# Two graph networks on one core: where VectorE's scalings and residual additions stand among its bias additions

## The chip, the cores and the metric

The kernel runs on one core of a Trainium2 chip. The metric is the device time of one execution in microseconds (us); less is better. Engines go by their names in the profile: PE (TensorE, matmuls), PEld (its weight loads), DVE (VectorE), ACT (ScalarE), POOL (GpSimd) and SP (SyncE, which issues the DMAs).

## What is computed

Two graph networks, one behind the other, over 128 graphs of 64 nodes with 384 features in fp32; each has two layers, and each result is added to its input and normalised. The change is in the second network. Cut to what matters:

```python
def layer(h, params):
    wl, b_l, ws, b_s, wr, b_r, g, beta = params
    u = jnp.einsum('bid,bjd->bij', h, h) / temper
    a = jax.nn.softmax(u, axis=-1)
    delta = a * adjacency_matrix
    attn = delta / (jnp.sum(delta, axis=-1, keepdims=True) + 1e-10)
    hl = h @ wl.T + b_l
    hs = h @ ws.T + b_s
    hr = h @ wr.T + b_r
    diag_a = jnp.diagonal(attn, axis1=1, axis2=2)
    ctx = jnp.einsum('bij,bjd->bid', attn * upper, hl) + diag_a[..., None] * hs \
        + jnp.einsum('bij,bjd->bid', attn * lower, hr)
    mean = ctx.mean(-1, keepdims=True)
    var = ctx.var(-1, keepdims=True)
    o = (ctx - mean) / jnp.sqrt(var + LN_EPS) * g + beta
    return (jax.nn.relu(o), None)
...
x = _layernorm(x + _L0_gnn_ref(x, adj, ...), axis=-1)
x = _layernorm(x + _L1_gnn_ref(x, adj, ...), axis=-1)
```

## The kernel before

The 8192 rows (nodes) are cut into 16 groups of 512, a group into four tiles of 128 rows. A step handles a pair of groups (g = 0, 1) through both layers (l = 0, 1), so it has four instances, k = 2l + g, and there are eight steps. The first and the last step are written out, the six between are a loop. All engines run their own instruction lists and meet at semaphores; the order within each list is written by hand.

The second network (`network1`) begins near 943 us of the span. In an instance TensorE makes twelve projections (L998), nine matmuls each: for each tile t an upper, a lower and a self one, called up0, low0, self0, up1 and so on here. Each goes into its own PSUM bank of a ring of six. Between up3 and low3 stands the head of the next instance: three transposes of its tiles (L960) and, where that instance is of the first layer (in k = 0 and k = 3), a transpose of the adjacency (L947) ahead of them, each in a bank of the same ring. Behind self3 come the parts of the next scores (L970), and the combines of the four tiles (L1010), again in ring banks, with the next scores (L979, L982) among them. A job may start when the job six places before it in the ring has been drained by VectorE; the drains are counted, so they come in the order of the jobs.

VectorE drains a projection by its bias addition (`add_bias`, L1263): up and low into `HB` (the profile writes n_hb), self into `HS` (n_hs). ScalarE then rounds `HB` to a high part (L1076) and POOL subtracts to get the low part (L1148), for up and low of each tile. POOL has other work: L1157 at an instance's start, L1161, the power of the variance, the masks.

What ends an instance k - 1 runs within instance k on VectorE. `statistics` sums the combines (L1288, L1289), takes mean and variance and ends with four L1304. In the next instance, `finish` scales the four tiles of the output (L1317, called S0 to S3 here); if the layer was the second one it also takes the relu and adds the group's input X (L1325, called R0 to R3). So S0 to S3 run in every instance, R0 to R3 in k = 0 (for group 1 of the step before) and k = 3 (for group 0). `finish` is called between low0 and self0. After self1 come `mask_exp` (L1272), up2, low2, self2, `diagonal` (L1277), up3, the head's drains (L1232, L1241 or L1243), low3, self3, `final_statistics` of R's output, the row maxima of the next scores (L1250), and `statistics` of this instance. The calls in `body`, before:

```python
add_bias(it, l, g, 0, (UPPER, LOWER))
before, ended = it if k else it - 1, None
if k or not first:
    ended = finish(it, before, *divmod((k - 1) % INST, PAIR))
add_bias(it, l, g, 0, (SELF,))
add_bias(it, l, g, 1)
mask_exp(it, l, g)
add_bias(it, l, g, 2)
```

Of the kernel before, what the change touches and what calls it, by code (L numbers as in the profile page):

```python
# [15 lines left out]
LAYERS = 2  # L16
P = 128
KC = D // P
GT = 4
GROUPS = GRAPHS * NODES // (GT * P)  # L20
PAIR = 2
STEPS = GROUPS // PAIR
INST = LAYERS * PAIR
# [49 lines left out]
def following(k):  # L73

    return divmod((k + 1) % INST, PAIR)
# [723 lines left out]
def network1(nc, core, x, adj, b_upper, b_self, b_lower, ln_w, ln_b, out):  # L799
# [7 lines left out]
    UPPER, LOWER, SELF = range(3)  # L807
# [20 lines left out]
    with ctx:  # L828
# [3 lines left out]
        def sem(name):  # L832
            return ctx.enter_context(nc.semaphore("n1_" + name))
# [29 lines left out]
        x_in, a_in = [core.next_x_in, sem("x_in1")], [core.next_a_in, sem("a_in1")]  # L863
# [7 lines left out]
        var_ready, sd_ready, o_ready, var2_ready, rs_ready, nb_ready, o_out = (  # L871
            sem(n) for n in ("var_ready", "sd_ready", "o_ready", "var2_ready", "rs_ready", "nb_ready", "o_out"))
# [329 lines left out]
        def _(dve):  # L1202
# [10 lines left out]
            count = [0]  # L1213

            def step(ins):

                count[0] += 1
                ins.then_inc(v_done, 1)
                return count[0]

            def own(it, k):
                dve.wait_ge(v_done, it * V_STEPS + k)

            def full(name, it):

                dve.wait_ge(bank_full, jobs.done(name, it))
                return bank[jobs.bank_of[name]]

            def masks(it, g):
                if not (isinstance(it, int) and it == 0 and g == 0):  # L1230
                    dve.wait_ge(a_free[1 - g], it + g)
                dve.tensor_copy(flat(AT[:, :, :]), full(("A", 0, g, 0), it - (g == 0))[:, :]).then_inc(drained, 1)  # L1232
# [12 lines left out]
            def maxima(it, l, g):  # L1245


                n = it * INST + (l * PAIR + g)
                dve.wait_ge(u_full, n + 1)
                dve.tensor_reduce(MX[:, :], high, AX.X, ALU.max).then_inc(mx_done, 1)  # L1250
                dve.wait_ge(mx_done, n + 1)
                dve.tensor_scalar(NT[:, :], MX[:, :], -TEMPER, None, ALU.mult).then_inc(bias_ready, 1)

            def add_bias(it, l, g, t, which=(UPPER, LOWER, SELF)):
                n = it * INST + (l * PAIR + g)
                for m in which:
                    ps = full(("R", l, g, (t, m)), it)
                    if m == SELF:
                        dst = HS[:, t, :]
                    else:  # L1260
                        dve.wait_ge(hl_lo, n * (2 * GT) + (2 * t + m + 1))
                        dst = HB[:, (2 * t + m) % SLOTS, :]
                    dve.tensor_tensor(dst, ps[:, 0:D], bias[:, l, m], ALU.add).then_inc(drained, 1)  # L1263

            def mask_exp(it, l, g):
                n = it * INST + (l * PAIR + g)
                if l == 0:
                    dve.wait_ge(a_free[g], it + 1)
                dve.wait_ge(p_lo, n + 1)
                dve.wait_ge(et_full, n + 1)  # L1270
                for side in (UPPER, LOWER):
                    ins = dve.tensor_tensor(EM[:, side], high, AM[g][:, side], ALU.mult)  # L1272
                ins.then_inc(em_done, 1)

            def diagonal(it, l, g):
                dve.wait_ge(es_done, it * INST + (l * PAIR + g + 2))
                dve.tensor_reduce(DG[:, :], ES[:, :, :], AX.X, ALU.add).then_inc(dg_done, 1)  # L1277
# [27 lines left out]
                                                   ALU.subtract, ALU.mult)  # L1305
                step(ins)

            def finish(now, it, l, g):


                if l == LAYERS - 1:
                    dve.wait_ge(x_in[g], (it + 1) * 16)
                own(now, count[0])
                dve.wait_ge(sd_ready, it * INST + (l * PAIR + g + 1))
                s = {}
                for t in range(GT):
                    ins = dve.scalar_tensor_tensor(O[g][:, t, :], O[g][:, t, :], FC[:, t:t + 1], beta[:, l, :], ALU.mult, ALU.add)  # L1317
                    if l == LAYERS - 1:
                        s[t] = step(ins)
                if l < LAYERS - 1:  # L1320
                    ins.then_inc(o_ready, 1)
                    return
                for t in range(GT):
                    own(now, s[t])
                    ins = dve.scalar_tensor_tensor(O[g][:, t, :], O[g][:, t, :], 0.0, X[g][:, t, :], ALU.max, ALU.add)  # L1325
                    if t == GT - 1:
                        ins.then_inc(x_free[g], 1)
                    else:
                        s[t] = step(ins)
                return s  # L1330

            def final_statistics(now, it, g, s):
                for t in range(GT):
# [12 lines left out]
            def minus_mean(it, g):  # L1346

                dve.wait_ge(rs_ready, it * PAIR + (g + 1))
                dve.scalar_tensor_tensor(NB[g][:, :], MV2[:, :, 0], -1.0, RS[g][:, :], ALU.mult, ALU.mult).then_inc(nb_ready, 1)

            def body(it, first=False, last=False):
                count[0] = V_RESIDUAL if first else 0
                for k in range(INST):
                    l, g = divmod(k, PAIR)
                    ahead = (it + (k == INST - 1), *following(k))
                    on = not (last and k == INST - 1)
                    add_bias(it, l, g, 0, (UPPER, LOWER))
                    before, ended = it if k else it - 1, None
                    if k or not first:
                        ended = finish(it, before, *divmod((k - 1) % INST, PAIR))  # L1360
                    add_bias(it, l, g, 0, (SELF,))
                    add_bias(it, l, g, 1)
                    mask_exp(it, l, g)
                    add_bias(it, l, g, 2)
                    diagonal(it, l, g)
                    add_bias(it, l, g, 3, (UPPER,))
                    if on:
                        if ahead[1] == 0:
                            masks(ahead[0], ahead[2])
                        split_t(*ahead)  # L1370
                    add_bias(it, l, g, 3, (LOWER, SELF))
                    if ended:
                        final_statistics(it, before, 1 - g, ended)
                    if on:
                        maxima(*ahead)
                    if ended:
                        minus_mean(before, 1 - g)
                    statistics(it, l, g)
                assert count[0] == V_STEPS, (count[0], V_STEPS)
# [9 lines left out]
                body(it)  # L1389
            body(STEPS - 1, last=True)  # L1390
            count[0] = 0
            ended = finish(STEPS, STEPS - 1, LAYERS - 1, 1)
            final_statistics(STEPS, STEPS - 1, 1, ended)
            minus_mean(STEPS - 1, 1)

# [30 lines left out]
```

## Time and profile before

| what | us |
|---|---|
| median of three runs | 1851.78 |
| lowest, highest | 1851.05, 1853.59 |
| the profiled execution's own time | 1853.36 |
| its span, first to last instruction | 1851.6 |
| PE busy | 1762.2 |
| DVE busy | 1423.8 |
| POOL busy | 785.9 |
| ACT busy | 641.0 |

The rows stand further below, as the profile gives them: an engine, a line of the kernel (L1263 is its line 1263), the tiles written and read with their shapes, and times in us from the span's start. Where a row of a timeline has several instructions (x4), its duration is that of all of them together; single ones come from narrow windows. An instruction's recorded duration includes its start and its end, which overlap with its neighbours on the same engine, so instructions that follow each other without a gap start closer together than they are long. In brackets stands the idle time before an instruction and what ended it.

### The profile page before, as it was taken

To read this page: it belongs to the slowest core of one execution; us is meant where nothing else is said; L and a number is where in the kernel's file an instruction comes from. 1 tells how busy PE (TensorE), PEld (TensorE's weight loads), DVE (VectorE), ACT (ScalarE), POOL (GpSimd) and SP (SyncE) were. 2 spreads that over 40 slices of the span, in tenths; PEclk is the share of its full clock that TensorE was granted. 3 is DMA by queue.
4 is the path that set the end of the run, shared out by engine and by line. 5 is a ranking of instruction groups with operands and counts; after the bars stand their busy time and mean duration, and the time that the engine had idled before them with its cause. 6 is when DMAs were issued, how large, how long until landed. Compare 5 with 4: busy or idle time off the path is not lost. (4 is left out here: it accounts for less than half of the span.)

```text
span 1851.6 us, 32106 instructions
## 1 busy us (share of the span) xinstructions
PE 1762.2 (95%) x10312; PEld 1663.7 (90%) x10312; DVE 1423.8 (77%) x3275; ACT 641.0 (35%) x1406; POOL 785.9 (42%) x866
## 2 busy tenths in 40 slices
PE   7999999999999999999879999999999999999994
PEld 6889989899798988989779999999999999999994
DVE  4676666757657676676758988989889898888987
ACT  3233233333332333333433343333333243342432
POOL 2244243243332442343334554545555455454543
PEclk9999999999999999999989999999999999999997
DMA  5011020100101001010130110202112021110200
GB/s 196 1 38 37 11 63 1 54 20 17 57 0 54 20 17 57 0 55 18 63 120 1 52 57 17 91 0 69 40 34 74 0 68 40 52 57 17 69 1 34
DMA packets 66320, 77.52 MB, mean 42 GB/s; under 512 B 19120, under 2 KB 66224, under 8 KB 66224
## 3 DMA queue, kind: packets, MB, share of 16 engines
q1 hardware_dynamic: 66224, 76.56, 13.0%
q14 instruction: 75, 0.61, 0.1%
q8 instruction: 21, 0.34, 0.1%
HBM read 51.38 MB, written 25.17 MB: 41 GB/s over the span
## 5 line engine op out<-in xcount | busy, mean ns | idle before, releaser
L998 PE MATMUL core_bank<-core_w,n_ht 128*128 128x384 f32 x3456 | 626.4, 337 | 14.2 <-DVE n_hs L1263 14.2
L998 PEld LDWEIGHTS core_bank<-core_w,n_ht 128*128 128x128 f32 x3456 | 597.8, 188 | 19.3 <-DVE n_hs L1263 19.3
L307 PE MATMUL core_bank<-n_ht,core_w 128*128 128x512 f32 x1728 | 404.9, 392 | 0.7 <-DVE n_ht L640 0.7
L307 PEld LDWEIGHTS core_bank<-n_ht,core_w 128*128 128x128 f32 x1728 | 324.6, 189 | 67.0 <-DVE n_ht L640 1.1
L1148 POOL TENSOR_TENSOR n_hl<-n_hb,n_hl 128x384 fp32r<-128x384 f32 x256 | 251.6, 1004 | 167.8 <-ACT n_hl L1076 165.5
L1076 ACT ACTIVATE n_hl<-n_hb 128x384 fp32r<-128x384 f32 x256 | 126.8, 523 | 438.9 <-DVE n_hb L1263 438.9
L647 DVE TENSOR_TENSOR n_n<-core_bank,n_n 128x512 fp32r<-128x512 f32 x192 | 128.1, 689 | 150.8 <-ACT n_n L413 133.3
L530 POOL TENSOR_TENSOR n_hl<-n_hb,n_hl 128x384 fp32r<-128x384 f32 x128 | 120.3, 941 | 246.8 <-ACT n_hl L429 218.6
L328 PE MATMUL core_bank<-core_w,n_ht 128*128 128x384 f32 x1152 | 217.3, 337 | 0.0
L413 ACT ACTIVATE n_n<-core_bank 128x512 fp32r<-128x512 f32 x192 | 112.9, 595 | 262.4 <-PE core_bank L307 262.4
L328 PEld LDWEIGHTS core_bank<-core_w,n_ht 128*128 128x128 f32 x1152 | 199.5, 188 | 2.5
L320 PE MATMUL core_u<-n_n,n_ht 128*128 128x256 f32 x1152 | 154.9, 296 | 15.7 <-DVE n_n L647 15.7
L320 PEld LDWEIGHTS core_u<-n_n,n_ht 128*128 128x128 f32 x1152 | 148.4, 202 | 23.7 <-issue 22.8
L1010 PE MATMUL core_bank<-n_hl,n_p 128*128 128x386 f32 x768 | 147.7, 341 | 0.0
L429 ACT ACTIVATE n_hl<-n_hb 128x384 fp32r<-128x384 f32 x128 | 67.4, 526 | 216.8 <-DVE n_hb L664 216.8
L1263 DVE TENSOR_TENSOR n_hb<-core_bank,n_bias 128x384 f32<-128x384 f32 x256 | 132.3, 547 | 11.5 <-DMA n_beta<-in_L_gnn_ln_b 6.7
L1010 PEld LDWEIGHTS core_bank<-n_hl,n_p 128*128 128x128 f32 x768 | 133.0, 189 | 0.0
L1166 POOL TENSOR_TENSOR n_fc<-n_vv,n_mhalf 128x4 f32<-128x4 f32 x32 | 42.0, 1313 | 209.4 <-DVE n_vv L1302 209.4
L534 POOL TENSOR_TENSOR n_sd<-n_mv,n_half 128x4 f32<-128x4 f32 x32 | 32.4, 1014 | 230.7 <-DVE n_mv L680 230.7
L664 DVE TENSOR_TENSOR n_hb<-core_bank,n_bias 128x384 f32<-128x384 f32 x128 | 71.1, 556 | 65.6 <-PE core_bank L328 65.5
L1317 DVE SCALAR_TENSOR_TENSOR core_o<-core_o,n_fc,n_beta 128x384 f32<-128x384 f32 x128 | 117.2, 974 | 0.1
L1304 DVE SCALAR_TENSOR_TENSOR core_o<-core_o,n_mv,n_gain 128x384 f32<-128x384 f32 x128 | 102.8, 865 | 0.0
(129 smaller groups left out, 2294.3 us busy)
## 6 DMA issues: line engine op xcount, KB each, us to landing
core_x<-in_x SPq DMA_DIRECT2D x16, 768.0 KB, 4.6
x<-core_o SPq DMA_DIRECT2D x16, 768.0 KB, 3.8
core_x<-x SPq DMA_DIRECT2D x16, 768.0 KB, 4.5
out<-core_o SPq DMA_DIRECT2D x16, 768.0 KB, 4.0
n_xt<-x SPq DMA_DIRECT2D x15, 768.0 KB, 4.8
core_a<-in_adj SPq DMA_DIRECT2D x64, 64.0 KB, 3.6
n_raw<-in_L_gnn_W_lin SPq DMA_DIRECT2D x2, 576.0 KB, 7.1
n_raw<-in_L_gnn_Wl SPq DMA_DIRECT2D x2, 576.0 KB, 10.0
```

The lines of the kernel that those rows point to most:

```text
L307: last = pe.matmul(ps[:, :], lhsT=W[l][side][a][:, k, c * P:(c + 1) * P], rhs=HT[g][b][:, k, :], start=(k == 0 and j == 0), stop=(k == KC ...
L320: last = pe.matmul(ubank[k][:, t * 2 * P:(t + 1) * 2 * P], lhsT=HT[g][a][:, c, cols], rhs=N[b][:, c, :, cols], start=(c == 0 and j == 0), ...
L328: last = pe.matmul(ps[:, 0:D], lhsT=HT[g][a][:, c, t * P:(t + 1) * P], rhs=W[l][2][b][:, c, :], start=(c == 0 and j == 0), stop=(c == KC - ...
L413: act.activation(N[0][:, i % KC, i // KC, :], bank[jobs.bank_of[name]][:, :], ACT.Copy).then_inc(n_hi, 1)
L530: pool.tensor_tensor(HL[1][:, t, 0:D], HB[:, t % SLOTS, :], as_f32(HL[0][:, t, 0:D]), ALU.subtract).then_inc(hl_lo, 1)
L647: dve.tensor_tensor(N[1][:, i % KC, i // KC, :], ps[:, :], as_f32(N[0][:, i % KC, i // KC, :]), ALU.subtract).then_inc(drained, 1)
L998: last = pe.matmul(ps[:, 0:D], lhsT=HT[g][:, a, c, t * P:(t + 1) * P], rhs=W[l][m][b][:, c, :], start=(c == 0 and j == 0), stop=(c == KC - ...
L1010: last = pe.matmul(ps[:, 0:HLW], lhsT=PR[a][:, side, t, :], rhs=HL[b][:, side, t, :], start=(side == UPPER and j == 0), stop=(side == LOWE ...
L1076: act.activation(HL[0][:, m, t, 0:D], HB[:, (2 * t + m) % SLOTS, :], ACT.Copy).then_inc(hl_hi, 1)
L1148: pool.tensor_tensor(HL[1][:, m, t, 0:D], HB[:, (2 * t + m) % SLOTS, :], as_f32(HL[0][:, m, t, 0:D]), ALU.subtract).then_inc(hl_lo, 1)
L1263: dve.tensor_tensor(dst, ps[:, 0:D], bias[:, l, m], ALU.add).then_inc(drained, 1)
L1317: ins = dve.scalar_tensor_tensor(O[g][:, t, :], O[g][:, t, :], FC[:, t:t + 1], beta[:, l, :], ALU.mult, ALU.add)
```

## The change

`finish` is cut in two, `scale` and `residual`, each of which takes the tiles it works on. VectorE's order in an instance was up0, low0, S0, S1, S2, S3, (R0, R1, R2, R3,) self0, up1, low1, self1. It becomes up0, low0, S0, S1, self0, S2, S3, up1, (R0, R1,) low1, (R2, R3,) self1. The wait for the variance's power stays ahead of S0; the wait for X moves from ahead of S0 to ahead of R0. The last call, behind the loop, keeps all scalings and then all residuals in a row. No instruction is added or taken away.

```diff
--- before.py
+++ after.py
@@ -1305,29 +1305,31 @@
                                                    ALU.subtract, ALU.mult)
                 step(ins)
 
-            def finish(now, it, l, g):
-
-
-                if l == LAYERS - 1:
-                    dve.wait_ge(x_in[g], (it + 1) * 16)
-                own(now, count[0])
-                dve.wait_ge(sd_ready, it * INST + (l * PAIR + g + 1))
+            def scale(now, it, l, g, tiles):
+
+                if 0 in tiles:
+                    own(now, count[0])
+                    dve.wait_ge(sd_ready, it * INST + (l * PAIR + g + 1))
                 s = {}
-                for t in range(GT):
+                for t in tiles:
                     ins = dve.scalar_tensor_tensor(O[g][:, t, :], O[g][:, t, :], FC[:, t:t + 1], beta[:, l, :], ALU.mult, ALU.add)
                     if l == LAYERS - 1:
                         s[t] = step(ins)
-                if l < LAYERS - 1:
+                if l < LAYERS - 1 and GT - 1 in tiles:
                     ins.then_inc(o_ready, 1)
-                    return
-                for t in range(GT):
+                return s
+
+            def residual(now, it, g, tiles, s):
+
+                if 0 in tiles:
+                    dve.wait_ge(x_in[g], (it + 1) * 16)
+                for t in tiles:
                     own(now, s[t])
                     ins = dve.scalar_tensor_tensor(O[g][:, t, :], O[g][:, t, :], 0.0, X[g][:, t, :], ALU.max, ALU.add)
                     if t == GT - 1:
                         ins.then_inc(x_free[g], 1)
                     else:
                         s[t] = step(ins)
-                return s
 
             def final_statistics(now, it, g, s):
                 for t in range(GT):
@@ -1354,12 +1356,21 @@
                     l, g = divmod(k, PAIR)
                     ahead = (it + (k == INST - 1), *following(k))
                     on = not (last and k == INST - 1)
+                    before, pl, pg = it if k else it - 1, *divmod((k - 1) % INST, PAIR)
+                    ended = {}
                     add_bias(it, l, g, 0, (UPPER, LOWER))
-                    before, ended = it if k else it - 1, None
                     if k or not first:
-                        ended = finish(it, before, *divmod((k - 1) % INST, PAIR))
+                        ended.update(scale(it, before, pl, pg, range(0, 2)))
                     add_bias(it, l, g, 0, (SELF,))
-                    add_bias(it, l, g, 1)
+                    if k or not first:
+                        ended.update(scale(it, before, pl, pg, range(2, GT)))
+                    add_bias(it, l, g, 1, (UPPER,))
+                    if ended:
+                        residual(it, before, pg, range(0, 2), ended)
+                    add_bias(it, l, g, 1, (LOWER,))
+                    if ended:
+                        residual(it, before, pg, range(2, GT), ended)
+                    add_bias(it, l, g, 1, (SELF,))
                     mask_exp(it, l, g)
                     add_bias(it, l, g, 2)
                     diagonal(it, l, g)
@@ -1389,7 +1400,8 @@
                 body(it)
             body(STEPS - 1, last=True)
             count[0] = 0
-            ended = finish(STEPS, STEPS - 1, LAYERS - 1, 1)
+            ended = scale(STEPS, STEPS - 1, LAYERS - 1, 1, range(GT))
+            residual(STEPS, STEPS - 1, 1, range(GT), ended)
             final_statistics(STEPS, STEPS - 1, 1, ended)
             minus_mean(STEPS - 1, 1)
 
```

## Rows read from the trace of the kernel before

**Rows 1.** The page's first part: busy us, share of the span, instructions
```profile
PE 1762.2 (95%) x10312; PEld 1663.7 (90%) x10312; DVE 1423.8 (77%) x3275; ACT 641.0 (35%) x1406; POOL 785.9 (42%) x866
```

**Rows 2.** Busy us (count) of PE, PEld, DVE, ACT, POOL; clock; DMA
```profile
1390.00:1500.00 110.00, 107.97 (x665) 106.62 (x665) 98.55 (x222) 38.37 (x95) 57.45 (x54) 1.00 0.15 46
```

**Rows 3.** Waits of PE in the second network: us, times, longest
```profile
PE core_bank L998 <- DVE n_hs L1263: 14.2, 16, 1.3
```

**Rows 4.** Timeline of PE in instance k=3: start, us, instructions, [idle before]
```profile
1484.63 3.40 PE L998 MATMUL core_bank<-core_w,n_ht 128*128 128x384 f32 x18 [0.71 <-DVE n_hs L1263]
...
1487.87 0.60 PE L947 MATMUL core_bank<-core_ident,core_a 128*128 128x128 f32 x4
...
1489.53 3.37 PE L998 MATMUL core_bank<-core_w,n_ht 128*128 128x384 f32 x18
```

**Rows 5.** The same in instance k=0, an earlier step
```profile
1402.35 3.40 PE L998 MATMUL core_bank<-core_w,n_ht 128*128 128x384 f32 x18 [1.32 <-DVE n_hs L1263]
...
1407.25 3.37 PE L998 MATMUL core_bank<-core_w,n_ht 128*128 128x384 f32 x18
...
1412.94 0.34 PE L979 MATMUL core_u<-n_hlo,n_identr 128*128 128x256 f32 x1
```

**Rows 6.** Timeline of DVE in instance k=3
```profile
1482.15 1.96 DVE L1325 SCALAR_TENSOR_TENSOR core_o<-core_o,core_x 128x384 f32<-128x384 f32 x4
...
1484.03 0.55 DVE L1263 TENSOR_TENSOR n_hs<-core_bank,n_bias 128x384 f32<-128x384 f32 x1
...
1484.49 1.01 DVE L1263 TENSOR_TENSOR n_hb<-core_bank,n_bias 128x384 f32<-128x384 f32 x2
...
1485.42 0.55 DVE L1263 TENSOR_TENSOR n_hs<-core_bank,n_bias 128x384 f32<-128x384 f32 x1
...
1488.01 0.55 DVE L1263 TENSOR_TENSOR n_hs<-core_bank,n_bias 128x384 f32<-128x384 f32 x1
```

**Rows 7.** Single instructions of DVE and POOL there, from narrow windows
```profile
1475.87 1.39 POOL L1157 TENSOR_TENSOR n_es<-n_e,n_am 128x512 f32<-128x512 f32 x1
...
1476.00 1.67 DVE L1304 SCALAR_TENSOR_TENSOR core_o<-core_o,n_mv,n_gain 128x384 f32<-128x384 f32 x1
...
1478.52 0.60 DVE L1317 SCALAR_TENSOR_TENSOR core_o<-core_o,n_fc,n_beta 128x384 f32<-128x384 f32 x1
...
1478.77 1.22 POOL L1148 TENSOR_TENSOR n_hl<-n_hb,n_hl 128x384 fp32r<-128x384 f32 x1 [1.52 <-ACT n_hl L1076]
...
1479.05 1.36 DVE L1317 SCALAR_TENSOR_TENSOR core_o<-core_o,n_fc,n_beta 128x384 f32<-128x384 f32 x1
...
1479.95 1.33 POOL L1148 TENSOR_TENSOR n_hl<-n_hb,n_hl 128x384 fp32r<-128x384 f32 x1
...
1480.33 1.37 DVE L1317 SCALAR_TENSOR_TENSOR core_o<-core_o,n_fc,n_beta 128x384 f32<-128x384 f32 x1
...
1485.68 0.86 POOL L1148 TENSOR_TENSOR n_hl<-n_hb,n_hl 128x384 fp32r<-128x384 f32 x1 [4.39 <-ACT n_hl L1076]
```

**Rows 8.** Timeline of DVE in instance k=1, its longest idle time
```profile
1440.80 0.69 DVE L1250 TENSOR_REDUCE n_mx<-core_u 128x4 f32<-128x512 f32 x1 [2.63 <-PE core_u L982]
```

**Rows 9.** Two lines of DVE: ns of one, least, median, most; first, last start
```profile
L1263 DVE TENSOR_TENSOR n_hb<-core_bank,n_bias x256: 541/546/559, 951.7 to 1823.7; 128x384 f32<-128x384 f32 x128
...
L1289 DVE SCALAR_TENSOR_TENSOR core_o<-n_hs,n_dg,core_bank x128: 601/606/611, 970.5 to 1831.6; 128x384 f32<-128x384 f32 x128
```

**Rows 10.** Timeline of DVE in instance k=0: self addition of tile 2
```profile
1405.73 0.55 DVE L1263 TENSOR_TENSOR n_hs<-core_bank,n_bias 128x384 f32<-128x384 f32 x1
```

**Rows 11.** Busy time by stage, from self1 in k=3 to the next instance
```profile
1485.42:1506.01 20.59, 20.59 (x133) 20.40 (x132) 19.65 (x52) 9.70 (x24) 13.30 (x14) 1.00 0.35 113
```

**Rows 12.** Timeline of ACT in instance k=0
```profile
1410.80 0.53 ACT L1076 ACTIVATE n_hl<-n_hb 128x384 fp32r<-128x384 f32 x1 [1.44 <-DVE n_hb L1263]
...
1412.08 0.77 ACT L1060 ACTIVATE n_hlo<-core_u 64x256 fp32r<-64x256 f32 x2 [0.75 <-PE core_u L970]
```

**Rows 13.** Timeline of PE in the last instance k=3
```profile
1821.78 3.40 PE L998 MATMUL core_bank<-core_w,n_ht 128*128 128x384 f32 x18 [0.57 <-DVE n_hs L1263]
```

## The prediction

> **What bounds the kernel now.** I read the page's busy shares and the busy time by stage first [rows 1, 2]. TensorE is busy 95% of the span, and 107.97 of 110 us of the second network at the full granted clock, with VectorE at 98.55. So TensorE sets the time there, and what can be won is what it waits. Next, the waits of TensorE in the second network [rows 3]: one line matters, L998 waiting on VectorE's self addition, 14.2 us in 16 waits. TensorE's timelines show where [rows 4, 5]: once in instance k=3 and once in k=0 of a step, ahead of the self projection of tile 2 (self2), 0.71 and 1.32 us in the two instances shown. The cause is in VectorE's timeline [rows 6, 7]: four scalings (S0 to S3) and four residuals (R0 to R3) stand between low0 and self0, so self0 comes only at 1484.03, and self2 needs self0's bank, six jobs back. Self0 ends at 1484.03 + 0.55 = 1484.58 and TensorE goes on at 1484.63, 0.05 us from drain to start.
>
> In plain starts such a wait costs more than its gap, since a job overlaps the one before it by 0.16 us (1484.63 + 3.40 = 1488.03 against the next start, 1487.87). Unstalled, self2 would start at 1484.63 - 0.71 - 0.16 = 1483.76, 0.87 us earlier, in k=0 at 1402.35 - 1.32 - 0.16 = 1400.87, 1.48 earlier. So some 2.4 us a step is the most that the change can give back here.
>
> **The scalings: no price.** S1 and S2 take 1.36 and 1.37 us where S0 takes 0.60 [rows 7]. POOL's two splits of tile 0 (L1148) run beside them, 1.22 and 1.33 us where one alone takes 0.86. The ends tell how: POOL's first ends at 1479.99, S1 0.42 later at 1480.41; POOL's second 0.87 after S1, at 1481.28; S2 0.42 after that, at 1481.70. They take turns, each waiting for the whole of the other. The change puts self0 where S2 stood, at 1480.33, so S2 starts at 1480.33 + 0.47 = 1480.80. It would still wait for POOL until 1481.28 and end at 1481.70 as before. Self0 is thus done in time that was lost anyway: VectorE is rid of 0.465 us, S3 and the signal that the next layer waits for keep their time, and self0 is drained at 1480.88, long before TensorE wants it at 1483.76. In instances 1 and 2, which have no residuals, that is all; VectorE idles 2.63 us there for the score bank [rows 8], so it is worth nothing.
>
> **The residuals: here is the price.** Before, they ran while POOL had nothing (its next work comes at 1485.68 [rows 7]), four in 1.96 us [rows 6], 0.55 each, 0.47 from start to start. No row shows one beside POOL. Its bounds are 0.55 (as it is) and 1.36 (S1). Which end is nearer? I sort VectorE's lines by what POOL does to them [rows 9]: L1263 and L1289, which read one tile from PSUM and one from SBUF, keep within 541 to 559 and 601 to 611 ns through the whole run, POOL beside them or not; L1317, which reads two full tiles from SBUF, stretches. L1325 reads O and X, both from SBUF, so I take it to stretch.
>
> The Trainium skill's page "SBUF — State Buffer", section "Who interferes with whom", says that a VectorE instruction with two SBUF inputs contends with a GpSimd instruction that reads SBUF. That would put the residual at the upper end, where the forecast below has it, while the lower end gives the second rival; no row here shows a residual beside POOL.
>
> Now the order of the change in k=3, from the start of the old R0 at 1482.15 [rows 6]. POOL starts on an upper addition 1.19 us after that addition starts (1484.49 to 1485.68), and I take it to be ready for the lower one as long after its start. VectorE starts an instruction 0.08 before the end of the last.
> - up1 1482.15, R0 1482.62, R1 1483.09 to 1483.63. POOL's split of up1 is ready at 1482.15 + 1.19 = 1483.34, waits for R1 and runs to 1483.63 + 0.87 = 1484.50.
> - low1 1483.55 to 1484.10; POOL's split of it is ready at 1484.74.
> - R2 starts 1484.02, waits for POOL until 1484.50, ends 0.42 later at 1484.92: 0.90 us instead of 0.55.
> - At 1484.92 POOL has been ready since 1484.74, R3 only since 1484.84. In the rows the one that was ready first goes first (POOL, ready at 1475.87, before the last L1304 at 1476.00, which then took 1.67 us [rows 7]). So POOL runs to 1485.79 and R3 ends at 1486.21: 1.37 us.
> - self1 starts at 1486.21 - 0.08 = 1486.13; before it was 1485.42 [rows 6].
>
> So VectorE leaves a burst D = +0.70 us later: -0.465 for self0, +0.35 for R2, +0.82 for R3. Every step behind it (mask, up2, low2, self2) is that much later.
>
> **What is late next.** Self2 and the third upper projection (up3) now find their banks. But the head follows, an adjacency transpose and three tile transposes, four short jobs that eat a bank each 0.42 us (1487.87 to 1489.53 [rows 4]). By the six-job ring they need low1, self1, up2 and low2, and the lower projection of tile 3 (low3) needs self2 drained, the end of the same VectorE stretch. Before, self2 ended at 1488.01 + 0.55 = 1488.56 [rows 6] and low3 started at 1489.53 [rows 4]: 0.97 us of slack. In k=0: 1405.73 + 0.55 = 1406.28 [rows 10] against 1407.25 [rows 5], again 0.97. Low3 starts at the earliest 0.05 behind the drain, so 0.92 us is all that TensorE can gain by low3. From there VectorE is nearly without a gap up to the next burst, 19.65 of 20.59 us busy [rows 11]. Most of the gaps are waits for ScalarE and POOL on VectorE's own results, which move with it; I take 0.05 for waits on TensorE (bounds 0 and 0.3). So its delay is carried from k=3 into k=0 and the second burst adds to it: 2 x 0.70 - 0.05 = 1.35. In k=0 low3 starts 1.35 - 0.92 = 0.43 us later than before: the stall is not removed, it moves to the transposes, and grows. Behind it, low3's addition on VectorE holds ScalarE's split and then its copy (L1060): before, the split began at 1410.80 and the copy only at 1412.08, waiting for TensorE [rows 12]. With 1.35 more the split is at 1412.15, over at 1412.68, the copy done 0.77 later at 1413.45. Before, TensorE's L979 came 0.09 behind that end, at 1412.94 [rows 5, 12]; now it could at 1413.54 and wants to at 1412.94 + 0.43 = 1413.37: 0.17. I take 0.1 (bounds 0 and 0.2), since two ScalarE instructions in a row overlap. In instance 1 VectorE's idle 2.63 us [rows 8] take up the delay, so nothing is carried to the next step.
>
> The sum: seven pairs of k=3 and the following k=0 at 0.43 + 0.1 = 0.53 make 3.7. The last k=3 has no head; there low3 already waits 0.57 us for self2 [rows 13] and moves by D, 0.7. Together +4.4 us. The profiled execution took 1853.36, a span of 1851.6 and 1.8 around it, so it would be 1857.8; it lies 1.6 over the median of the three runs, 1851.78 (1851.05 to 1853.59), and I put the shift on the median: 1856.2.
>
> Other edits: VectorE's wait for the load of X moves from ahead of S0 to ahead of R0, with R0 and all after it queued behind; X was loaded a step earlier, so it is met. X is given free about 2 us later, and what SyncE loads behind that is used a step later: nothing. The closing call behind the loop keeps its order: nothing. The granted clock stays at 1.00 across stalls of 1.32 us [rows 2, 5], and I put nothing on it.
>
> **The rivals.** In general a pair costs 2D - 0.97 plus the ScalarE term, so the change breaks even near D = 0.46.
> - *R3 goes before POOL.* Only 0.10 us decide: POOL ready at 1484.74, R3 at 1484.84; the nearest row was decided by 0.13. Then R3 takes 0.55, D is -0.12, there is no ScalarE term: 7 x (-0.24 - 0.92) - 0.1 = -8.2, so 1843.6.
> - *The residual doesn't stretch.* For it: no row shows it stretched. Against it: the sorting above. D is -0.465, 7 x (-0.93 - 0.92) - 0.5 = -13.4, so 1838.4. This is the case in which the change does what it says.
> - *No difference.* R2 and R3 both wait, but 0.1 us less each than the scalings did, as they have no factor to load (0.55 alone against 0.60). D is 0.5: 7 x (1.0 - 0.97) + 0.5 = +0.7, so 1852.5.
>
> **How the numbers follow.** The forecast, both residuals waiting: 0.60, own range 1853.5 to 1860 (D from 0.55 to 0.85, the ScalarE term from 0 to 0.2). R3 first 0.14, no difference 0.12, no stretch 0.10, none of them 0.04. A measurement of this kernel can tell about 0.2%, 3.7 us, so slower begins at 1855.5: three quarters of the forecast's chance, 0.45. Its other 0.15, the third rival and 0.01 of what is left make 0.28 within; the two fast rivals and 0.03 make 0.27 faster. The range takes in the forecast's ends and R3 first: 1842 to 1860; outside are no stretch and some 0.08 beyond.
>
> **What would show it.** In the changed kernel's profile: no wait of TensorE ahead of self2, and S2 still near 0.9 us behind self0 (right for the scalings); L1325's mean near (0.55 + 0.55 + 0.90 + 1.37) / 4 = 0.84 us (0.55 in the second rival, 0.64 in the first); TensorE's waits on VectorE put down to the transposes' line L960 instead of L998, about 0.6 us in k=3 and 2 in k=0. No waits at all, or a stretch of VectorE between the bursts that absorbs the 0.7, would make it wrong.

## The result

| | median, us | runs | ratio to before, 95% interval |
|---|---|---|---|
| before | 1851.91 | 5, 1851.05 to 1853.91 | |
| changed | 1842.90 | 5, 1841.48 to 1843.66 | 0.9949 [0.9938, 0.9960] |

The change makes the kernel 9.0 us faster, where I had put it 4.4 slower. The time is nearly that of the first rival (1843.6). The span of the profiled execution fell from 1851.6 to 1841.1 us.

TensorE's waits in the second network, after (as [rows 3]: us, times, longest):

```profile
PE core_bank L960 <- DVE n_hb L1263: 4.0, 7, 0.7
PE core_bank L998 <- DVE n_hs L1263: 1.3, 1, 1.3
```

Of 14.2 us in 16 waits, 1.3 us in one wait are left on L998, in the last instance; the others are seven waits on the transposes' line L960, one a step. The stretch of [rows 2], after:

```profile
1390.00:1500.00 110.00, 109.26 (x676) 108.17 (x675) 98.51 (x225) 39.40 (x96) 58.79 (x55) 1.00 0.15 46
```

TensorE is busy 109.26 of 110 us (107.97 before), VectorE as long as before, 98.51. Now VectorE's timeline of an instance k=3, which answers to [rows 6]: start, us, instructions:

```profile
1472.12 1.01 DVE L1263 TENSOR_TENSOR n_hb<-core_bank,n_bias 128x384 f32<-128x384 f32 x2
1473.06 1.90 DVE L1315 SCALAR_TENSOR_TENSOR core_o<-core_o,n_fc,n_beta 128x384 f32<-128x384 f32 x2
1474.88 0.54 DVE L1263 TENSOR_TENSOR n_hs<-core_bank,n_bias 128x384 f32<-128x384 f32 x1
1475.35 1.43 DVE L1315 SCALAR_TENSOR_TENSOR core_o<-core_o,n_fc,n_beta 128x384 f32<-128x384 f32 x2
1476.70 0.54 DVE L1263 TENSOR_TENSOR n_hb<-core_bank,n_bias 128x384 f32<-128x384 f32 x1
1477.17 1.01 DVE L1328 SCALAR_TENSOR_TENSOR core_o<-core_o,core_x 128x384 f32<-128x384 f32 x2
1478.11 0.54 DVE L1263 TENSOR_TENSOR n_hb<-core_bank,n_bias 128x384 f32<-128x384 f32 x1
1478.58 1.22 DVE L1328 SCALAR_TENSOR_TENSOR core_o<-core_o,core_x 128x384 f32<-128x384 f32 x2
1479.71 0.55 DVE L1263 TENSOR_TENSOR n_hs<-core_bank,n_bias 128x384 f32<-128x384 f32 x1
```

L1315 is the scaling, L1328 the residual. Up1 starts 1476.70 - 1472.12 = 4.58 us behind up0, where R0 stood before (4.56): self0 was done in lost time, as forecast. Self1 starts 7.59 behind up0. In the kernel before it was 7.83, the mean of its eight instances k=3 (7.84 in k=0). The forecast had it at 7.83 + 0.70. R1, R2 and R3 and POOL's two splits of tile 1 singly, from narrow windows, in order of start:

```profile
1477.64 0.54 DVE L1328 SCALAR_TENSOR_TENSOR core_o<-core_o,core_x 128x384 f32<-128x384 f32 x1
...
1477.89 1.02 POOL L1148 TENSOR_TENSOR n_hl<-n_hb,n_hl 128x384 fp32r<-128x384 f32 x1 [2.05 <-ACT n_hl L1076]
...
1478.58 0.75 DVE L1328 SCALAR_TENSOR_TENSOR core_o<-core_o,core_x 128x384 f32<-128x384 f32 x1
...
1479.24 0.55 DVE L1328 SCALAR_TENSOR_TENSOR core_o<-core_o,core_x 128x384 f32<-128x384 f32 x1
...
1479.29 1.23 POOL L1148 TENSOR_TENSOR n_hl<-n_hb,n_hl 128x384 fp32r<-128x384 f32 x1 [0.38 <-ACT n_hl L1076]
```

POOL is ready for up1 1.19 us behind its start (1477.89), waits for R1, which ends at 1478.18, and ends at 1478.91, 0.73 behind R1; the forecast said 0.87. R2 ends 0.42 behind POOL, at 1479.33. So R3 starts at 1479.24, 0.05 before POOL is ready for low1 at 1479.29, instead of 0.10 after, and it is POOL that waits.

TensorE in an instance k=0, against [rows 5]:

```profile
1399.58 0.60 PE L960 MATMUL core_bank<-core_ident,n_xt 128*128 128x128 f32 x4
1400.92 1.12 PE L960 MATMUL core_bank<-core_ident,n_xt 128*128 128x128 f32 x8 [0.74 <-DVE n_hb L1263]
1401.85 2.35 PE L998 MATMUL core_bank<-core_w,n_ht 128*128 128x384 f32 x12
```

The wait has moved to the second tile transpose, which needs up2, and low3 starts at 1401.85. Self2 on VectorE:

```profile
1401.25 0.54 DVE L1263 TENSOR_TENSOR n_hs<-core_bank,n_bias 128x384 f32<-128x384 f32 x1
```

It ends at 1401.25 + 0.54 = 1401.79, so low3 starts 0.06 behind it. That is what the forecast had put as TensorE's new limit.

### The profile page after: what moved, and what is told of

It is laid out like the page before. It is cut to its first block and busy times, and to the rows that moved or that the text cites. A ratio compares the mean times of both kernels' runs of the same rounds, so it can differ in the third digit from the quotient of the medians.

```text
span 1841.1 us, 32110 instructions
## 1 busy us (share of the span) xinstructions
PE 1760.3 (96%) x10312; PEld 1664.1 (90%) x10312; DVE 1411.1 (77%) x3275; ACT 641.1 (35%) x1406; POOL 794.3 (43%) x866
## 5 line engine op out<-in xcount | busy, mean ns | idle before, releaser
L998 PE MATMUL core_bank<-core_w,n_ht 128*128 128x384 f32 x3456 | 621.5, 336 | 1.3 <-DVE n_hs L1263 1.3
L998 PEld LDWEIGHTS core_bank<-core_w,n_ht 128*128 128x128 f32 x3456 | 597.7, 188 | 2.0 <-DVE n_hs L1263 1.6
L1148 POOL TENSOR_TENSOR n_hl<-n_hb,n_hl 128x384 fp32r<-128x384 f32 x256 | 260.1, 1034 | 133.3 <-ACT n_hl L1076 131.6
L530 POOL TENSOR_TENSOR n_hl<-n_hb,n_hl 128x384 fp32r<-128x384 f32 x128 | 120.4, 941 | 247.5 <-ACT n_hl L429 219.4
L1315 DVE SCALAR_TENSOR_TENSOR core_o<-core_o,n_fc,n_beta 128x384 f32<-128x384 f32 x128 | 105.2, 862 | 0.0
```

The lines of the kernel that those rows point to most:

```text
L530: pool.tensor_tensor(HL[1][:, t, 0:D], HB[:, t % SLOTS, :], as_f32(HL[0][:, t, 0:D]), ALU.subtract).then_inc(hl_lo, 1)
L998: last = pe.matmul(ps[:, 0:D], lhsT=HT[g][:, a, c, t * P:(t + 1) * P], rhs=W[l][m][b][:, c, :], start=(c == 0 and j == 0), stop=(c == KC - ...
L1148: pool.tensor_tensor(HL[1][:, m, t, 0:D], HB[:, (2 * t + m) % SLOTS, :], as_f32(HL[0][:, m, t, 0:D]), ALU.subtract).then_inc(hl_lo, 1)
```

## The experiments

Two theories stood against each other. *Turns*: VectorE's instructions with two SBUF tiles and POOL's splits wait for each other, and TensorE follows the end of self2. *Order*: what helps is that the additions stand between the scalings and the residuals, so that no long stretch lies between two drains. D is how much later self1 starts behind up0 than in the kernel before, the mean of the instances k=3. The step is the time from one k=3 to the next in the middle of the loop; it was 111.25 us before. The third column is the formula that I draw from these runs below; it holds while TensorE waits for VectorE, and "none" stands where it has no such wait left.

| kernel | D, us | 111.25 + 2D - 1.11 | step, us | median, us | ratio to before, 95% interval |
|---|---|---|---|---|---|
| changed | -0.25 | 109.64 | 109.62 | 1842.90 | 0.9949 [0.9938, 0.9960] |
| e1 scalings alone in pairs | -0.46 | 109.22 | 109.19 | 1839.32 | 0.9928 [0.9911, 0.9945] |
| e2 residuals alone in pairs | +0.21 | 110.56 | 110.56 | 1850.03 | 0.9984 [0.9974, 0.9994] |
| e3 zero read by pointer | -0.07 | 110.00 | 110.01 | 1845.19 | 0.9956 [0.9939, 0.9972] |
| e4 residuals behind low1 | +0.88 | 111.90 | 111.93 | 1861.47 | 1.0043 [1.0026, 1.0059] |
| e5 small splits of tile 1 | -0.46 | 109.22 | 109.22 | 1839.23 | 0.9929 [0.9912, 0.9945] |
| e6 before, small splits of tile 0 | -1.51 | none | 108.63 | 1835.50 | 0.9907 [0.9891, 0.9924] |
| e9 late R3 | +0.52 | 111.18 | 111.16 | 1853.91 | 1.0009 [1.0000, 1.0019] |
| e10 mask in lost time | see there | none | 108.59 | 1836.68 | 0.9910 [0.9896, 0.9923] |

The medians of before, run beside them, were 1853.17 (e1 to e4), 1851.65 (e5 to e9) and 1852.55 (e10 to e12).

**e1, the scalings alone.** Against the changed kernel:

```diff
-                    add_bias(it, l, g, 1, (UPPER,))
                     if ended:
-                        residual(it, before, pg, range(0, 2), ended)
-                    add_bias(it, l, g, 1, (LOWER,))
-                    if ended:
-                        residual(it, before, pg, range(2, GT), ended)
-                    add_bias(it, l, g, 1, (SELF,))
+                        residual(it, before, pg, range(GT), ended)
+                    add_bias(it, l, g, 1)
```

> One part of the change alone: scalings in pairs around self0, the four residuals in one burst right behind S3, ahead of up1. Theory of turns (VectorE's instructions with two SBUF tiles and POOL's splits wait for each other, and TensorE follows the end of self2): the residuals run before POOL's split of up1 is ready, so none waits (mean of the residual 0.55 us), self1 comes 0.46 us earlier in its instance than in the kernel before (0.21 earlier than in the changed kernel), a step is shorter by 2 x 0.46 + 0.92 + 0.16 = 2.0 us, in all about -14.5 us: 1837. Theory of order (what helps is that additions stand between the scalings and the residuals, so that no long stretch lies between two drains): the residual burst stands again, so part of the gain is lost, 1844 to 1848.

Measured -13.9 us, and no residual waits (least, median, most):

```profile
L1328 DVE SCALAR_TENSOR_TENSOR core_o<-core_o,core_x x64: 542/544/552, 1036.0 to 1824.3; 128x384 f32<-128x384 f32 x64
```

Half of the change gives more than the whole.

**e2, the residuals alone.** Against the changed kernel:

```diff
-                        ended.update(scale(it, before, pl, pg, range(0, 2)))
+                        ended.update(scale(it, before, pl, pg, range(GT)))
                     add_bias(it, l, g, 0, (SELF,))
-                    if k or not first:
-                        ended.update(scale(it, before, pl, pg, range(2, GT)))
```

> The other part alone: four scalings in one burst ahead of self0 as before, residuals in pairs behind up1 and low1. Theory of turns: S1 and S2 wait for POOL as before (1.36 us each), self0 is no longer done in lost time, R2 waits 0.2 us as in the changed kernel; self1 comes 0.2 us later than in the kernel before; a step changes by 2 x 0.2 - 0.97 = -0.6 us, in all about -4: 1848. TensorE's waits at the transposes, about 0.5 us in k=3 and 1 us and more in k=0. Theory of order: the residuals are the longer half of what stood ahead of self0, in time that TensorE saw, so most of the gain is here: 1843 to 1845.

Measured 3.1 us faster than before. With e1 this settles which part carries most of the gain: the pairs of scalings. The pairs of residuals give 3.1 us by themselves, since self0 no longer stands behind the residuals; beside the pairs of scalings they cost (e1 against the whole change), for what they put ahead of self1.

**e3, the residual's zero from SBUF.** Against the changed kernel, in `residual`:

```diff
-                    ins = dve.scalar_tensor_tensor(O[g][:, t, :], O[g][:, t, :], 0.0, X[g][:, t, :], ALU.max, ALU.add)
+                    ins = dve.scalar_tensor_tensor(O[g][:, t, :], O[g][:, t, :], scratch[:, 0:1], X[g][:, t, :], ALU.max, ALU.add)
```

> The changed kernel, with the residual's zero read from a column in SBUF (as the scaling reads its factor) instead of a constant in the instruction. It tests why POOL ended 0.74 us after R1 where it ends 0.87 us after a scaling. Theory P (the operand read through a pointer keeps POOL out to the end of the instruction): 0.605 us alone, POOL ends 0.87 after R1, R2 takes 0.90 us, POOL's split of low1 is ready ahead of R3 and R3 waits for it, 1.37 us; self1 0.8 us later than in the kernel before, a step +0.8 us, in all 1857 to 1859, slower than before. Theory Q (the pointer costs its 0.06 us alone; the shorter hold has to do with max and add, or with X): POOL still ends 0.74 after R1, R3 still goes first, 1844 to 1845.

R1, then POOL's split of up1, and R3 (one instance):

```profile
1698.18 0.60 DVE L1328 SCALAR_TENSOR_TENSOR core_o<-core_o,n_scratch,core_x 128x384 f32<-128x384 f32 x1
...
1698.37 1.15 POOL L1148 TENSOR_TENSOR n_hl<-n_hb,n_hl 128x384 fp32r<-128x384 f32 x1 [2.05 <-ACT n_hl L1076]
...
1699.85 0.60 DVE L1328 SCALAR_TENSOR_TENSOR core_o<-core_o,n_scratch,core_x 128x384 f32<-128x384 f32 x1
```

The residual is now as long as a scaling, 0.60, and POOL still ends 0.74 behind R1 (1699.52 against 1698.78). So the pointer is not the reason why POOL ends sooner behind a residual: theory Q holds.

**e4, the residuals behind low1.** Against the changed kernel the four residuals stand in one call between low1 and self1.

```diff
-                    add_bias(it, l, g, 1, (UPPER,))
-                    if ended:
-                        residual(it, before, pg, range(0, 2), ended)
-                    add_bias(it, l, g, 1, (LOWER,))
+                    add_bias(it, l, g, 1, (UPPER, LOWER))
                     if ended:
-                        residual(it, before, pg, range(2, GT), ended)
+                        residual(it, before, pg, range(GT), ended)
```

> The changed kernel with the four residuals in one burst between low1 and self1, where POOL has both splits of tile 1 to do. Theory of turns: R1 and R2 wait for a whole split each (about 1.2 us each instead of 0.55), self1 comes 0.85 us later in its instance than in the kernel before, a step +0.8 us, in all 1856 to 1860, slower than before though every addition that TensorE waited for in the kernel before comes early. Theory of order: self0, up1 and low1 are drained earlier than in any other order, so at least as fast as the changed kernel, 1838 to 1843.

Measured 8.3 us slower than before (1861.47, somewhat over the 1856 to 1860 expected; in the profiled run two steps are 1.5 us longer by a lower clock, told at the end), with two residuals of each burst at 1.22 us:

```profile
L1328 DVE SCALAR_TENSOR_TENSOR core_o<-core_o,core_x x64: 539/550/1219, 1040.1 to 1850.9; 128x384 f32<-128x384 f32 x64
```

The residual does stretch, as the forecast took from the sorting of lines. The rule of the Trainium skill's page "SBUF — State Buffer", section "Who interferes with whom", on two SBUF inputs agrees with this row. The theory of order, by which this kernel had to be the fastest, is out.

**e5 and e6, POOL's splits made small.** In `split_r` of POOL the tiles named work on 16 of 384 columns; e5 is the changed kernel with tile 1, e6 the kernel before with tile 0. The edit of e5:

```diff
-                    pool.tensor_tensor(HL[1][:, m, t, 0:D], HB[:, (2 * t + m) % SLOTS, :], as_f32(HL[0][:, m, t, 0:D]),
+                    w = 16 if t in (1,) else D
+                    pool.tensor_tensor(HL[1][:, m, t, 0:w], HB[:, (2 * t + m) % SLOTS, 0:w], as_f32(HL[0][:, m, t, 0:w]),
                                        ALU.subtract).then_inc(hl_lo, 1)
```

> The changed kernel; POOL's splits of tile 1 work on 16 of the 384 columns alone (the rest of that low part is left at zero, set once at the start), so POOL keeps nobody waiting beside the residuals. Theory of turns: R2 takes 0.55 us, self1 comes 0.46 us earlier than in the kernel before and 0.2 earlier than in the changed kernel, a step is 109.2 us long, in all as fast as the scalings alone, a ratio to before of 0.993. Without turns: R2 stays at 0.75 us and the time at that of the changed kernel, 0.995.

> The kernel before, all in its old order; POOL's splits of tile 0 work on 16 of the 384 columns alone (the rest of that low part is left at zero). Theory of turns: S1 and S2 take 0.6 us instead of 1.37, self0 is drained 1.5 us earlier, at about 5.4 us behind up0 instead of 7.0, and TensorE wants it at 6.2, so the waits of the kernel before are gone with no change of the order; TensorE is busy throughout, a step 109.2 us, ratio 0.993. Theory of order: eight instructions still stand ahead of self0, so the waits stay, ratio near 1.0.

In e5 the residuals fall to 0.54 us, and D and the step are those of e1. In e6 the scalings keep to 0.6 us and TensorE has no gap left in four steps:

```profile
L1318 DVE SCALAR_TENSOR_TENSOR core_o<-core_o,n_fc,n_beta x128: 599/605/618, 982.3 to 1822.0; 128x384 f32<-128x384 f32 x128
```

```profile
1170.00:1610.00 440.00, 440.00 (x2721) 436.49 (x2720) 381.36 (x905) 158.48 (x386) 206.01 (x219) 1.00 0.14 46
```

So the waits of the kernel before were POOL's doing: eight instructions still stand ahead of self0, and with POOL out of the way nothing waits. A step of 108.6 us, and not the 109.2 expected, is what TensorE needs by itself.

**e8, other forms of the scaling.** Against the changed kernel, in `scale`:

```diff
-                    ins = dve.scalar_tensor_tensor(O[g][:, t, :], O[g][:, t, :], FC[:, t:t + 1], beta[:, l, :], ALU.mult, ALU.add)
+                    ins = dve.scalar_tensor_tensor(O[g][:, t, :], O[g][:, t, :], 1.0 if t == 1 else FC[:, t:t + 1], beta[:, l, :], ALU.max if t == 0 else ALU.mult, ALU.add)
```

> The changed kernel with two forms of the scaling: S0 with max instead of mult (its factor still read through a pointer), S1 with mult by the constant 1.0 (no pointer); the values of tiles 0 and 1 are other ones by that. It asks why POOL ends 0.87 us after a scaling and 0.73 after a residual. If the operation decides, POOL ends 0.73 after S0 and 0.87 after S1. If the factor's column decides, 0.87 after S0 and 0.73 after S1. If it is neither (POOL's splits of tile 0 themselves, or the third tile that is read), 0.87 after both. The time is that of the changed kernel within some us in all cases.

S0 (max), POOL's split of up0, S1 (constant), POOL's split of low0:

```profile
1172.23 0.61 DVE L1315 SCALAR_TENSOR_TENSOR core_o<-core_o,n_fc,n_beta 128x384 f32<-128x384 f32 x1
...
1172.48 1.23 POOL L1148 TENSOR_TENSOR n_hl<-n_hb,n_hl 128x384 fp32r<-128x384 f32 x1 [2.02 <-ACT n_hl L1076]
...
1172.75 1.37 DVE L1315 SCALAR_TENSOR_TENSOR core_o<-core_o,n_beta 128x384 f32<-128x384 f32 x1
...
1173.67 1.33 POOL L1148 TENSOR_TENSOR n_hl<-n_hb,n_hl 128x384 fp32r<-128x384 f32 x1
```

POOL ends 0.87 behind S0 (1173.71 against 1172.84) and 0.88 behind S1 (1175.00 against 1174.12): neither the operation nor the pointer makes the difference. The time, one run, was 1842.23. That leaves the third tile that the instruction reads (`beta` or X) or POOL's splits of tile 0 themselves, and for these the trace of the kernel before has rows that the prediction did not use. In its first instance there are no scalings, and the splits run alone. Up0, low0 and up1:

```profile
952.90 1.02 POOL L1148 TENSOR_TENSOR n_hl<-n_hb,n_hl 128x384 fp32r<-128x384 f32 x1 [4.85 <-ACT n_hl L1076]
...
953.87 1.02 POOL L1148 TENSOR_TENSOR n_hl<-n_hb,n_hl 128x384 fp32r<-128x384 f32 x1
...
954.84 0.87 POOL L1148 TENSOR_TENSOR n_hl<-n_hb,n_hl 128x384 fp32r<-128x384 f32 x1
```

A split of tile 0 takes 1.02 us alone, one of tile 1 0.87. So both end 0.15 sooner behind the instruction they waited for than they last alone, 0.87 and 0.73. One number explains the two. The third tile is ruled out by e5 and e6, where splits of one length, 16 columns, wait for a residual and for a scaling. In e5, a split of tile 1 alone (first instance), then R1 and the split that waits for it:

```profile
955.57 0.22 POOL L1149 TENSOR_TENSOR n_hl<-n_hb,n_hl 128x16 fp32r<-128x16 f32 x1 [0.62 <-ACT n_hl L1076]
...
1039.47 0.55 DVE L1329 SCALAR_TENSOR_TENSOR core_o<-core_o,core_x 128x384 f32<-128x384 f32 x1
...
1039.72 0.37 POOL L1149 TENSOR_TENSOR n_hl<-n_hb,n_hl 128x16 fp32r<-128x16 f32 x1 [2.05 <-ACT n_hl L1076]
```

In e6, a split of tile 0 alone, then S0 and the split that waits for it:

```profile
953.72 0.22 POOL L1149 TENSOR_TENSOR n_hl<-n_hb,n_hl 128x16 fp32r<-128x16 f32 x1 [3.62 <-ACT n_hl L1076]
...
1036.12 0.60 DVE L1318 SCALAR_TENSOR_TENSOR core_o<-core_o,n_fc,n_beta 128x384 f32<-128x384 f32 x1
...
1036.37 0.43 POOL L1149 TENSOR_TENSOR n_hl<-n_hb,n_hl 128x16 fp32r<-128x16 f32 x1 [1.52 <-ACT n_hl L1076]
```

POOL ends 0.07 behind R1 (1040.09 against 1040.02) and 0.08 behind S0 (1036.80 against 1036.72), both some 0.15 sooner than 0.22. So what counts is how long the split itself lasts. The full splits of tile 2 take 1.02 us as those of tile 0 do, and those of tile 3 take 0.87; why even tiles take longer than odd ones no run here shows.

**e9, R3 a little later.** Against the changed kernel, ahead of R3:

```diff
+                    if t == GT - 1 and 0 not in tiles:
+                        for c in (1, 7):
+                            dve.tensor_scalar(scratch[:, c:c + 1], FC[:, 0:1], 0.0, None, ALU.mult)
                     own(now, s[t])
```

> The changed kernel with two instructions of one column between R2 and R3 (some 0.15 us), so that R3 asks about 0.1 us after POOL's split of low1 is ready and no longer 0.04 before it. Theory of turns: POOL goes first, R3 takes 1.1 to 1.2 us instead of 0.55, self1 comes 0.5 us later than in the kernel before, a step changes by 2 x 0.5 - 1.1 = -0.1 us: the whole gain is gone, 1851 to 1854, by 0.15 us of work. If who goes first doesn't hang on that: self1 0.15 us later than in the changed kernel, a step 0.3 us longer, 1845 to 1846.

```profile
1179.80 0.75 DVE L1331 SCALAR_TENSOR_TENSOR core_o<-core_o,core_x 128x384 f32<-128x384 f32 x1
1180.47 0.20 DVE L1329 TENSOR_SCALAR n_scratch<-n_fc 128x1 f32<-128x1 f32 x2
1180.59 1.20 DVE L1331 SCALAR_TENSOR_TENSOR core_o<-core_o,core_x 128x384 f32<-128x384 f32 x1
...
1180.51 0.87 POOL L1148 TENSOR_TENSOR n_hl<-n_hb,n_hl 128x384 fp32r<-128x384 f32 x1 [0.38 <-ACT n_hl L1076]
```

POOL is ready at 1180.51, now 0.08 before R3 at 1180.59 where it was 0.05 behind, and R3 takes 1.20 us, up to 0.41 behind POOL's end. TensorE's waits in the second network become

```profile
PE core_bank L960 <- DVE n_hb L1263: 9.1, 14, 1.0
...
PE core_bank L960 <- DVE n_hs L1263: 2.0, 5, 0.4
```

that is two or three a step, in k=3 too, where the forecast had put them. The whole gain is gone, ratio 1.0009, by 0.12 us of other work on VectorE in each burst. The step alone is still 0.09 us shorter than before (111.16 against 111.25); in the profiled run the end is longer, as TensorE waits 2.1 us in the last k=3 and runs at 1.2 GHz for 3.4 us behind that. This is the fork of the prediction, taken the other way. The Trainium skill's page "SBUF — State Buffer", section "Who interferes with whom", says that issue order decides who blocks; these rows agree, with 0.05 and 0.08 us between the two.

**e10 to e12, a faster version, and the comparison on one chip.** e10 is e1 with self0 ahead of S1 and the first mask ahead of S2; against e1:

```diff
-                        ended.update(scale(it, before, pl, pg, range(0, 2)))
+                        ended.update(scale(it, before, pl, pg, range(0, 1)))
                     add_bias(it, l, g, 0, (SELF,))
                     if k or not first:
+                        ended.update(scale(it, before, pl, pg, range(1, 2)))
+                    mask_exp(it, l, g, UPPER)
+                    if k or not first:
                         ended.update(scale(it, before, pl, pg, range(2, GT)))
...
-                    mask_exp(it, l, g)
+                    mask_exp(it, l, g, LOWER)
```

> A version meant to be faster than both kernels, and a test of the reading that an instruction with one tile in PSUM is free beside POOL: the scalings alone in pairs as before it (residual burst right behind S3), and now self0 stands in S1's wait for POOL (up0, low0, S0, self0, S1) and the first of the two masks (L1272) in S2's wait. Theory of turns: S1 and S2 end when they did, so self2 comes 0.6 us earlier than with the scalings alone, and that is enough for TensorE to have no wait in the second network's steps: a step of 108.6 us, as with the small splits of tile 0, against 109.2; in all about 4 us faster than the scalings alone, ratio to before 0.990 to 0.991. If the mask waits for POOL too, nothing is won on the scalings alone, 0.993.

> The scalings alone in pairs, beside the changed kernel on one chip: by their steps (109.19 against 109.62 us) and their ends, 3 to 4 us faster than the changed kernel, ratio to before 0.993 against 0.995. If the residual pairs are worth something by themselves, it is no faster than the changed kernel.

> The changed kernel as it is, for comparison on the same chip: ratio to before 0.995.

Five runs each: e10 1836.68 us (1834.40 to 1837.17), e11 1839.43 (1837.22 to 1840.09; ratio 0.9927 [0.9913, 0.9940]), e12 1842.92 (1841.95 to 1843.79; 0.9946 [0.9933, 0.9960]). The scalings alone beat the whole change by 3.5 us, and e10 is 2.8 us better again. Its instance k=0:

```profile
1388.05 1.02 DVE L1263 TENSOR_TENSOR n_hb<-core_bank,n_bias 128x384 f32<-128x384 f32 x2 [0.53 <-PE core_bank L998]
1388.99 0.61 DVE L1316 SCALAR_TENSOR_TENSOR core_o<-core_o,n_fc,n_beta 128x384 f32<-128x384 f32 x1
1389.51 0.55 DVE L1263 TENSOR_TENSOR n_hs<-core_bank,n_bias 128x384 f32<-128x384 f32 x1
1389.98 0.90 DVE L1316 SCALAR_TENSOR_TENSOR core_o<-core_o,n_fc,n_beta 128x384 f32<-128x384 f32 x1
1390.81 0.68 DVE L1272 TENSOR_TENSOR n_em<-core_u,n_am 128x512 f32<-128x512 f32 x1
1391.41 1.29 DVE L1316 SCALAR_TENSOR_TENSOR core_o<-core_o,n_fc,n_beta 128x384 f32<-128x384 f32 x2
```

S3 ends 4.65 us behind up0 (1391.41 + 1.29 - 1388.05), as it does in the changed kernel (4.66), with the mask done on the way; the mask is not stretched by POOL. D, taken at self1, is -0.46 as in e1, but self2 comes another 0.6 us earlier. TensorE has no gap in the four steps from 1170 to 1610 us, and the step is e6's. So in these steps nothing more can be won on VectorE.

## Why the prediction was wrong

**The scalings: right.** Self0 in S2's place, S2 at 0.91 us (0.90 forecast), S3 where it was. e1 shows that this alone gives more than the whole gain.

**That a residual stretches beside POOL: right.** R2 does here, and in e4 two of four last 1.22 us.

**The step that failed: when POOL is done behind R1.** I wrote that POOL "runs to 1483.63 + 0.87". The 0.87 was measured on splits of tile 0, behind S0 and S1; the splits beside the residuals are those of tile 1, and they end 0.73 behind. The number looked right since [rows 7] has such a split alone at 0.86, so that it seemed to begin anew when its turn came. In fact a split that has waited ends 0.15 us sooner behind the other instruction than it lasts alone (e8, e5 and e6), and tile 0's are 0.15 longer than tile 1's; I had compared a waiting split of the one with a free one of the other. With 0.73, R2 takes 0.76 instead of 0.90 (0.75 measured) and R3 is ready at 1484.70, before POOL at 1484.74. The rest of the forecast hung on that order: R3 takes 0.55 and not 1.37. So D is -0.465 + 0.21 = -0.26; measured -0.25. e9 shows that this one choice is most of the difference between the forecast and what came: with POOL first the kernel is 2.3 us slower than before instead of 9.0 faster, where the forecast had 4.4 slower. D is then +0.52 and not +0.70, since R2 waits 0.20 instead of 0.35 and R3 0.65 instead of 0.82, with 0.12 for the added work.

**That I let it stand on 0.10 us: a chance too small.** The first rival named this fork, its margin and its time. A margin of a tenth of a microsecond, made of five durations from other rows, is no ground for 0.60 against 0.14.

**What is late next, and the price of D: right in kind, near in size.** The wait moves to the transposes, low3 follows self2's drain (0.05 forecast, 0.06 measured), delay is carried from k=3 into k=0 and not beyond k=1. The price holds from D = -0.46 to +0.88, as the table shows, with a constant of -1.11 where I had -0.97. The 0.92 stands: from self1 in k=0 to the next k=3 a step takes 73.5 us in all kernels that the formula covers, and 74.45 before. The chain from self1 in k=3 to the next up0 lost 0.19 us and not 0.05 (21.13 us before, 20.94 after and in e1, e2, e4 and e9): of it 0.07 us is a short wait at the last combine that went, and about 0.1 a shorter gap ahead of the next up0, in each of these. That lies within the bounds of 0 to 0.3. The 0.1 for ScalarE's copy did not show: e4 and e9, with D of 0.88 and 0.52, are on the line without it.

**The sum.** With the measured terms: seven pairs of 2 x (-0.25) - 0.19 - 0.92 = -1.61 make -11.3, and the last k=3 D, -0.25: -11.5. The seven from k=3 to k=3 went from 777.6 to 766.4 us in the traces, -11.2. The two spans differ by 10.5, the rest being the part ahead of them (the second network's first scaling starts at 981.3 us after, 980.2 before). The medians differ by only 9.0, as the profiled run of the kernel before was 1.45 us over its median and that of the changed kernel 0.1 over its own. I had put 2.4 us a step as the most that could be given back; e6 shows 2.6 (111.25 against 108.63).

**The rivals.** The first came, with D -0.25 where it had -0.12, for the shorter wait of R2. That its time came within 0.7 us is in part luck: its sum was -8.2 where the measured terms make -11.5. The second (no stretch) is refuted by R2 here and by e4; its time is nearly that of e1 (1838.4 against 1839.32), since there no residual meets POOL. The third, that R2 and R3 both wait but 0.1 us less each, did not come either, as R3 does not wait.

## What to carry to other kernels

Where two engines take turns, as here, the place of an instruction can decide more than the number of instructions: look for work that doesn't need what is fought over and put it into the wait (e10), and keep the rest where the other engine is idle (e1). A duration under contention holds for the pair of instructions that it was measured on; before it is carried to another pair, compare how long each lasts alone. And where a forecast turns on who is ready first by a tenth of a microsecond, give both outcomes nearly the same chance, or find the version in which it doesn't matter.

## What the runs showed of the hardware that was not expected

In e4 TensorE waited 0.78 and 1.01 us in one head (for self1, then up2):

```profile
1408.84 0.65 PE L960 MATMUL core_bank<-core_ident,n_xt 128*128 128x128 f32 x4 [0.78 <-DVE n_hs L1263]
1410.50 1.89 PE L960 MATMUL core_bank<-core_ident,n_xt 128*128 128x128 f32 x8 [1.01 <-DVE n_hb L1263]
```

Its granted clock then fell from 2.4 to 1.2 GHz, for 3.4 us (columns as in [rows 2]):

```profile
1408.80:1410.60 1.80, 0.75 (x5) 0.52 (x6) 1.80 (x4) 0.51 (x1) 0.00 (x0) 1.00 0.40 65
1410.60:1414.00 3.40, 3.40 (x14) 3.40 (x15) 2.92 (x6) 2.92 (x7) 2.77 (x2) 0.50 0.52 197
1414.00:1420.00 6.00, 6.00 (x41) 5.88 (x41) 5.32 (x16) 1.74 (x4) 3.73 (x5) 1.00 0.00 0
```

This came in two of the steps, which were 113.4 us long instead of 111.93, 1.5 us more. The second fall followed waits of 0.75 and 1.00 us; waits of the same lengths in an earlier step left the clock at full, as did a single wait of 1.3 us in the kernel before. The longer wait was not the worse one either: in the last k=3, one of 2.5 us in e4 left the clock at full, and one of 2.1 us in e9 was followed by 3.4 us at 1.2 GHz:

```profile
1822.43:1825.84 3.41, 3.41 (x12) 3.41 (x12) 1.30 (x3) 0.74 (x2) 3.41 (x3) 0.50 0.00 0
```

What decides between them these runs do not show.
